# Second layer of a two-layer transformer kernel: five evacuations moved within their quads, a tanh buffer of its own, and the last product with values ahead of the output projection

**Trace summary.** How to read it: one execution, slowest core, us unless ns; L and a number is a source line. 1 busy time by engine, 2 the same in 40 slices (tenths; PEclk the granted TensorE clock), 3 DMA queues, 4 the chain that set the end, 5 groups by cost and what they waited for, 6 DMA issues and landing times.

```text
span 519.6 us, 9688 instructions; the slowest of 8 cores (514.2 to 519.6 us)
## 1 busy us (share of the span) xinstructions
PE 491.9 (95%) x3308; PEld 421.7 (81%) x3308; DVE 417.6 (80%) x891; ACT 296.5 (57%) x813; POOL 341.4 (66%) x502
## 2 busy tenths in 40 slices
PE   9899899999999999999999999999999988979892
PEld 8688788888888888888888888889988966757671
DVE  2879989889979988978987987869878887766575
ACT  3478567657666766766756656621312876755600
POOL 0769989998999975964943951998577864172100
PEclk9999999999999999999999999999999998989999
DMA  7255131323123230230220220223131321010001
GB/s 154 105 160 173 52 112 62 103 81 107 56 70 117 80 100 25 80 100 3 84 79 2 82 81 1 81 83 103 75 101 49 103 71 53 1 43 2 1 1 40
DMA packets 13009, 37.36 MB, mean 72 GB/s; under 512 B 1824, under 2 KB 2080, under 8 KB 12832
## 3 DMA queue, kind: packets, MB, share of 16 engines
q1 hardware_dynamic: 12960, 36.73, 22.5%
HBM read 36.20 MB, written 0.52 MB: 71 GB/s over the span
## 4 chain that ended last, share of the span: by engine, by line
PE 76%; DVE 10%; ACT 5%; issue 3%; POOL 3%; DMA 2%; SPq 1%; DVEq 0%; POOLq 0%; ACTq 0%
PE bank L572 22%; PE bank L574 21%; PE bank L573 21%; PE bank L943 3%; PE bank L738 2%; DMA stage<-in_w_kv 2%; PE bank L931 1%; ACT probs L1331 1%; PE bank L962 1%; DVE newton L1690 1%; ACT probs L1195 1%; POOL wq_l L439 1%; ACT probs L1205 1%; DVE probs L1764 1%; DVE newton L1695 1%
## 5 line engine op out<-in xcount | busy, mean ns | idle before, releaser
L437 POOL CAST wq_h<-stage 128x256 fp32r<-128x256 f32 x92 | 52.4, 570 | 60.0 <-PE bank L574 49.7
L439 POOL TENSOR_TENSOR wo_l<-stage,wo_h 128x256 fp32r<-128x256 f32 x96 | 83.9, 874 | 7.7
L439 POOL TENSOR_TENSOR wq_l<-stage,wq_h 128x256 fp32r<-128x256 f32 x92 | 76.5, 832 | 7.4
L1149 ACT ACTIVATE work<-bank 64x512 f32<-64x512 f32 (+3 forms) x113 | 63.7, 569 | 26.8 <-PE bank L574 16.1
L572 PE MATMUL bank<-xT_h,wq_h 128*128 128x512 f32 (+1 forms) x200 | 72.2, 361 | 3.9 <-DVE wq_l L1476 1.7
L574 PE MATMUL bank<-xT_h,wq_l 128*128 128x512 f32 (+1 forms) x200 | 70.5, 352 | 0.0
L573 PE MATMUL bank<-xT_l,wq_h 128*128 128x512 f32 (+1 forms) x200 | 70.3, 352 | 0.0
L572 PE MATMUL bank<-wo_h,aT_hl 128*128 128x512 f32 x152 | 60.9, 400 | 2.1 <-DVE aT_hl L1476 1.2
L437 POOL CAST wo_h<-stage 128x256 fp32r<-128x256 f32 x96 | 58.2, 607 | 3.6 <-PE bank L574 3.6
L573 PE MATMUL bank<-wo_l,aT_hl 128*128 128x512 f32 x152 | 59.4, 391 | 0.0
L574 PE MATMUL bank<-wo_h,aT_hl 128*128 128x512 f32 x152 | 59.4, 391 | 0.0
(11 more groups left out here) (167 smaller groups left out, 1437.2 us busy)
## 6 DMA issues: line engine op xcount, KB each, us to landing
stage<-in_w_o SPq DMA_DIRECT2D x16, 512.0 KB, 3.6
stage<-in_w_q SPq DMA_DIRECT2D x14, 512.0 KB, 3.9
stage<-in_w_kv SPq DMA_DIRECT2D x16, 256.0 KB, 2.6
stage<-in_w_down SPq DMA_DIRECT2D x4, 512.0 KB, 3.7
probs<-in_xT SPq DMA_DIRECT2D x4, 256.0 KB, 5.7
stage<-in_w_q SPq DMA_DIRECT2D x4, 256.0 KB, 8.4
xn<-in_x SPq DMA_DIRECT2D x1, 1024.0 KB, 7.3
stage<-in_w_up0a SPq DMA_DIRECT2D x2, 512.0 KB, 4.1
```

Source lines behind the costliest of these rows:

```text
L437: nc.gpsimd.tensor_copy(w_h[key][:, piece], raw).then_inc(s_high, 1)
L439: last = nc.gpsimd.tensor_tensor(w_l[key][:, piece], raw, word(w_h[key][:, piece]), ALU.subtract)
L1149: return nc.scalar.activation(dst, src, ACT.Copy)
```

**Starting point.**

| what | value |
|---|---|
| median of three runs | 521.73 us (521.32 to 521.79) |
| the profiled execution's own time | 521.37 us |
| its span on the slowest core (core 4) | 519.6 us |
| spans of the eight cores | 514.2 to 519.6 us |
| TensorE busy | 491.9 us, 95% |
| VectorE busy | 417.6 us, 80% |
| GpSimd busy | 341.4 us, 66% |
| ScalarE busy | 296.5 us, 57% |
| TensorE's share of the chain that ended last | 76% |
| TensorE idle ahead of the transposes after the keys, quad 2 and quad 6 | 1.64 us and 1.81 us |
| TensorE idle ahead of the transposes in quad 7 | 1.44 us |
| mean granted clock, 435 to 441 us, and VectorE busy there | 0.72, 5.37 us |

**Computes.**

```python
x = _layernorm(x + _L0_attn_ref(...), axis=-1)   # rotary, window of 128, 32 heads of 128
x = _layernorm(x + _L0_ffn_ref(...), axis=-1)
x = _layernorm(x + _L1_attn_ref(...), axis=-1)   # below
x = _layernorm(x + _L1_ffn_ref(...), axis=-1)

qkv = hidden_states @ w_attn + b_attn            # 32 heads of 16
scores = jnp.einsum('bqhd,bkhd->bhqk', q, k) * SCALE
scores = jnp.where(causal, scores + bias, -jnp.inf)
attn = jax.nn.softmax(scores, axis=-1)
out = jnp.einsum('bhqk,bkhd->bqhd', attn, v).reshape(B, S, HIDDEN) @ w_proj + b_proj

x1, x2 = jnp.split(jnp.einsum('bsk,mk->bsm', x, w12) + b12, 2, axis=-1)
return jnp.einsum('bsm,nm->bsn', jax.nn.silu(x1) * x2, w3) + b3
```

**Modification.** In quad 0 VectorE's `l1_q_low(3)` goes behind the first masks. In quads 2 and 6 ScalarE's and VectorE's key evacuations move within their lists: in quad 2 ahead of one exponential, in quad 6 VectorE's into the middle of a layer norm. In quad 7 ScalarE's copy of the transposed tokens goes ahead of one exponential. The first token tile's tanh gets a buffer of 256 columns, used by both halves in turn, in place of a weight stage, and no longer waits for the last weights. At the end the product with values of quad 11 comes first, then the whole projection, then the whole down product, and the fill has 14 transposes in place of 24.

```diff
--- before.py
+++ after.py
@@ -45,7 +45,7 @@
 LOAD_NO = {name: m for m, (name, _, _) in enumerate(LOADS)}
 EARLY = 2
 FIRST_FILL, LN_FILL, SCORES_FILL, SOFTMAX_FILL = 20, 24, 12, 12
-QUERY_FILL, OWN_LN_FILL = 10, 24
+QUERY_FILL, OWN_LN_FILL = 10, 14
 Q0_STAGE = ((0, 512), (1, 512), (0, 0), (1, 0))
 SLOT = {name: slot for name, slot, _ in LOADS}
 
@@ -76,6 +76,7 @@
 
         v1 = sb("v1", [P, TT, HID])
         q1_l = sb("q1_l", [P, CH, TT, P], f32r)
+        tanh0 = sb("tanh0", [P, 256])
         ring = sb("ring", [P, 4, 512])
         aT_hl = sb("aT_hl", [P, 2, 4, SEQ], f32r)
         probs_all = sb("probs", [P, 2048])
@@ -122,7 +123,7 @@
 
         brows = stage[:, 0, :].rearrange("p (s f) -> p s f", s=2)
         gates = [b.rearrange("p (s f) -> p s f", s=2) for b in (tables[:, 0:2 * HID], probs_all[:, 0:2 * HID])]
-        tanhs = [b.rearrange("p (s f) -> p s f", s=2) for b in (stage[:, 1, 0:HID], work_all[:, 0:HID])]
+        tanhs = tanh0[:, :].unsqueeze(1).to_broadcast([P, 2, 256]), work_all[:, 0:HID].rearrange("p (s f) -> p s f", s=2)
 
 
         k1_h, k1_l = (b[:, :, :, :].rearrange("p l b k -> p (l b) k") for b in (k_hl, q_hl))
@@ -1129,11 +1130,9 @@
                         l1_recip_transposes(out_of(n))
             own_gated_transposes(0, 0)
             own_gated_transposes(0, 1)
-            l1_proj(1, range(CH - 1))
             l1_pv(QUADS - 1)
-            own_down(0, range(2))
-            l1_proj(1, (CH - 1,))
-            own_down(0, range(2, HC))
+            l1_proj(1, range(CH))
+            own_down(0, range(HC))
             fill(bank[2][:, 0:P], OWN_LN_FILL)
             own_transposes(1)
             own_up(1, 0)
@@ -1361,8 +1360,8 @@
 
             def own_tanh(i, half):
                 act.wait_ge(s2_add, 2 * i + half + 1)
-                if i == half == 0:
-                    act.wait_ge(s_split[1], len(LOADS))
+                if i == 0:
+                    after(act, s2_g, half)
                 nc.scalar.activation(tanhs[i][:, half, :], gates[i][:, half, 0:256], ACT.Tanh,
                                      scale=0.5).then_inc(s2_tanh, 1)
 
@@ -1437,14 +1436,18 @@
                     l1_recipT(out_of(n) - 1)
                 if n + 1 < QUADS:
                     l1_exp(4 * n + 5)
-                    l1_exp(4 * n + 6)
                 if n == 7:
                     own_xT_high(0)
                 if n + 1 < QUADS:
+                    l1_exp(4 * n + 6)
+                if n == 2:
+                    l1_k_high(0, 1)
+                    l1_k_high(1, 1)
+                if n + 1 < QUADS:
                     l1_exp(4 * n + 7)
-                if n in (2, 6):
-                    l1_k_high(n // 4 * 2, 1)
-                    l1_k_high(n // 4 * 2 + 1, 1)
+                if n == 6:
+                    l1_k_high(2, 1)
+                    l1_k_high(3, 1)
                 if n in (6, 11):
                     l1_pT(4 * n + 3)
                 if 4 < n < 10:
@@ -1897,7 +1900,6 @@
             for u in range(4):
                 l1_mask(u)
             l1_q_low(2)
-            l1_q_low(3)
             l1_values(2)
             for n in range(QUADS):
                 if n == QUADS - 1:
@@ -1917,12 +1919,18 @@
                     l1_mask(4 * n + 6)
                     l1_mask(4 * n + 7)
                 if n == 0:
+                    l1_q_low(3)
                     l1_values(3)
-                elif n in (2, 6):
-                    if n == 6:
-                        layernorm(4)
-                    l1_k_low(n // 4 * 2, 1)
-                    l1_k_low(n // 4 * 2 + 1, 1)
+                elif n == 2:
+                    l1_k_low(0, 1)
+                    l1_k_low(1, 1)
+                elif n == 6:
+                    ln_stats(4)
+                    ln_rsqrt(4, (0, 1))
+                    l1_k_low(2, 1)
+                    l1_k_low(3, 1)
+                    ln_rsqrt(4, (2, 3))
+                    ln_apply(4)
                 elif n == 5:
                     l1_residual(0)
                 elif n == 7:
```

**After the run.** The kernel now needs 1.1% less time.

The changed kernel takes 515.93 us (median of four runs, 515.12 to 516.57); the kernel before, beside it on the same chip, took 521.76 us. The ratio is 0.9887, with a 95% interval of 0.9870 to 0.9904: some 5.9 us are gone (5.0 to 6.8).

What follows compares the result with a forecast made beforehand. TensorE was taken to set the second layer's pace, idling for PSUM banks ScalarE and VectorE had yet to empty. Terms summing to 4.3 us, plus 1.7 for the clock, less 0.8, gave 516.5 us, between 514.0 and 519.3.

Steps and rivals of the forecast that it cites:

- Quad 2, keys ahead of an exponential: Second layer, quad 2: exchanging ScalarE's key evacuation with the exponential before it brings the next transposes forward by 0.88 us.
- Quad 6, VectorE's keys inside a layer norm: Quad 6: splitting VectorE's layer norm to empty its key half sooner gives 0.99 us; the rest fits before the next masks.
- Quad 7, token copy ahead of an exponential: Quad 7: the copy of the transposed tokens passes one exponential, for 0.60 us.
- The end: After the last quad: values first and down product last free the projection's last chunk from two down chunks, saving 1.7 us.
- The shorter fill: Clock drops ahead of the last up and down products, costing 8 us, some 525 us in all; slower given 0.05.
- Tanh buffer: First tile's tanh: ScalarE is freed, but TensorE's up projection runs until 478.76 and the next masks start no sooner; 0.1 us.
- The failed step, quad 0: Quad 0, query residue moved: about nothing, as masks await the last exponential and the residue fills VectorE's 1.47 us gap.
- The clock: After both key waits, dips to 0.72 should go with waits at 0.8 us: half counted, 1.7 us, less 0.8 us.

**Why the prediction was right, and where one step failed.**

The forecast was 516.5 us, between 514.0 and 519.3; the measured time is 515.93. The main cause of the gain is that PSUM banks come free earlier where TensorE waited for them, in the second layer's quads, 3.18 us by the medians of eight cores; the new order at the end gives another 1.54 us. With the quads' moves alone the kernel took 517.63 us and with the new end alone 519.92, against 522.13 for the kernel before beside them; the whole change took 515.93 against 521.76. What is left of the 5.9 us, about 1.1 us, is found by subtraction (0.3 to 2.1 us with the interval of the ratio) and is put down to TensorE's clock: filling its idle time alone gave 1.2 us (0.4 to 2.0).

Point by point:

- **Quad 2, keys ahead of an exponential: forecast 0.88 us, measured 0.87.** The engine's list was the wait: ScalarE did something not yet needed while TensorE stood. The size could be read as the length of what was passed.
- **Quad 6, VectorE's keys inside a layer norm: forecast 0.99 us, measured 0.94.** The rest of the norm, put off behind the keys, fitted before the next masks, as forecast.
- **Quad 7, token copy ahead of an exponential: forecast 0.60 us, measured 0.60.**
- **The end: forecast 1.7 us, measured 1.54.** The two chunks of the down product did leave the way of the projection's last chunk. The last normalising step now starts 7.03 us after the last mask begins (8.94 before), but the residual 2.91 us after that step (2.54 before): three chunks of the projection that came ahead of the values before now come behind them.
- **The shorter fill: its feared side didn't come.** From the second residual to the next up sum, past the fill, took 8.70 us (8.71 before), so no lower clock cost time there.
- **Tanh buffer: forecast 0.1 us, measured none.** With the old buffer put back into the changed kernel, the time stayed: 516.19 us, 0.9888 of the kernel before.
- **The failed step, quad 0: forecast "about nothing", measured 0.77 us.** The argument was that values leave earlier, but that the query residue, moved behind the masks, would fill VectorE's 1.47 us gap ahead of the last value tile. For that its two operations had to take about as long as in their old place, where four took 2.98 us. In the new place the two took 0.79 us, from 419.26 to the addition at 420.05, so the earlier values were not lost again.
- **The clock: counted 1.7 us, less 0.8 us for what other engines would hold back.** Neither figure was right by itself, and that their difference, 0.9 us, lies near the 1.1 us left over is luck in part. Nothing was held back: from the first mask to the end of the span the quickest of the eight cores took 106.47 us before and the quickest after 101.73, 4.74 us less, where the five shorter steps sum to 4.72. And the clock doesn't cost every core the same: in the profile before, four of eight cores lost 0.7 to 0.9 us behind quad 2 and three of them 1.2 to 1.5 us behind quad 6, the rest nothing. The time is that of the slowest core, so it carries what the cores that fall lose. With the idle times filled and no wait shortened, the kernel before took 1.2 us less (0.4 to 2.0).

The failed step, in rows of core 4. The timeline of the kernel before, VectorE and TensorE in quad 0: residue of the last two query chunks, TensorE's transposes that wait for the value tile before the last, its last matmul for the last value tile, and the addition of that tile.

```profile
412.89 2.98 DVE L1751 SCALAR_TENSOR_TENSOR q_l<-tables,headscale_t,v_hl 128x256 fp32r<-128x256 f32 x4
...
416.52 0.87 PE L943 MATMUL bank<-ident_t,probs 128*128 128x128 f32 x6 [0.79 <-DVE v L1737]
...
420.27 0.40 PE L574 MATMUL bank<-wo_h,xT_l 128*128 128x512 f32 x1
...
420.71 0.69 DVE L1737 TENSOR_TENSOR v<-bank,tables 128x512 f32<-128x512 f32 x1 [1.47 <-PE bank L574]
```

The changed kernel, the same engines, and the first GpSimd row after its break:

```profile
412.99 1.53 DVE L1754 SCALAR_TENSOR_TENSOR q_l<-tables,headscale_t,v_hl 128x256 fp32r<-128x256 f32 x2
...
414.97 0.69 DVE L1740 TENSOR_TENSOR v<-bank,tables 128x512 f32<-128x512 f32 x1 [0.45 <-PE bank L575]
...
415.75 0.87 PE L944 MATMUL bank<-ident_t,probs 128*128 128x128 f32 x6
...
419.26 0.87 DVE L1754 SCALAR_TENSOR_TENSOR q_l<-tables,headscale_t,v_hl 128x256 fp32r<-128x256 f32 x2
...
419.52 0.40 PE L575 MATMUL bank<-wo_h,xT_l 128*128 128x512 f32 x1
...
420.05 0.68 DVE L1740 TENSOR_TENSOR v<-bank,tables 128x512 f32<-128x512 f32 x1
420.12 0.40 POOL L438 CAST wo_h<-stage 128x256 fp32r<-128x256 f32 x1 [2.82 <-PE bank L575]
```

With two residue operations fewer ahead of it, the value tile before the last is added 0.8 us earlier; TensorE no longer waits 0.79 us for it, and its product for the last value tile ends at 419.92 in place of 420.67. Two residue operations took 1.53 us at 412.99, while GpSimd split weights, and 0.87 us by their row at 419.26, where the addition follows at 420.05, in the 2.82 us in which GpSimd stood idle. Over all cores of all six kernels, the 48 such operations in the new place took 0.475 to 0.482 us each, and the 336 that ran beside GpSimd's splits 0.58 to 0.96 us. That GpSimd's work is what slows them agrees with every one of them, but wasn't tried by itself. The Trainium skill ("SBUF — State Buffer", section "Who interferes with whom") says that a VectorE instruction with two SBUF inputs contends with a GpSimd instruction that reads SBUF; these operations have two such inputs, and the rows agree. With 0.79 us in place of 1.49 us, the last value tile is added 0.7 us sooner, about the 0.77 us by which the time from the first mask to this addition became shorter.

**What to carry to other kernels.**

Look at what stands in an engine's list ahead of the copy that frees a bank: where TensorE waited for the copy and what preceded it was needed only later, exchanging the two gained the length of what was passed (0.87 and 0.60 us in quads 2 and 7), and the four moves in the quads gave 3.18 us with no work taken away. A chain that ended last may have a twin of the same length: the tanh chain did, and with the other moves in place freeing it gave nothing. An operation's time can depend on its place (here 0.48 us against 0.58 to 0.96): price it with what the other engines do where it goes, not where it came from.

**What the runs showed of the hardware.**

The same idle time in the same program lowers TensorE's clock on one core and not on another. Timeline of the kernel before on core 2, quad 2 and the next transposes:

```profile
431.11 0.55 PE L943 MATMUL bank<-ident_t,ring 128*128 128x128 f32 x3 [1.65 <-DVE q_hl L1743]
...
432.40 0.84 PE L943 MATMUL bank<-ident_t,probs 128*128 128x128 f32 x6
```

and on core 4:

```profile
434.13 0.55 PE L943 MATMUL bank<-ident_t,ring 128*128 128x128 f32 x3 [1.64 <-DVE q_hl L1743]
...
435.44 1.54 PE L943 MATMUL bank<-ident_t,probs 128*128 128x128 f32 x6
```

After 1.65 us idle core 2 goes on at full speed; after 1.64 us core 4 takes 1.54 us for what took 0.84 us, and its window from 435 to 441 had a mean granted clock of 0.72, a mixture of the levels 1.2 and 2.4 GHz. The forecast took the 1.44 us ahead of quad 7's transposes for harmless, since the clock had stayed at full behind it. In the kernel before, five cores waited 1.48 to 1.49 us there and none fell; in the kernel with ten filler transposes in the waits of quads 2 and 6 one core fell behind 1.49 us in that very place. With these idle times at 0.76 to 0.90 us, as they are on every core with the quads' moves, the steps behind them were alike on all cores in three profiles of eight cores each: the changed kernel, the one with the old tanh, and the one with the quads' moves alone. The Trainium skill ("TensorE: Matmul & The Clock Gate", Part 1) gives 1.2 GHz for an idle TensorE and 2.4 GHz for a busy one. The near halved pace of core 4, 1.54 us in place of 0.84, agrees with these two levels.
